# Pair maps turned whole, outputs in two bursts, and one mixing step of six on GpSimd

## The chip, the cores and the metric

The kernel runs on one core of a Trainium2 chip. The metric is the device time of one execution, in microseconds, as the median of several runs. The span of a profiled execution is the time from its first to its last recorded instruction.

## The reference

Patches of an input of 64 x 90 x 750 values become 64 x 46 tokens of 192 channels. Two blocks follow, each an attention and a layer of experts, all with a residual around a layer norm. The change touches the second attention alone, cut here to what matters (B = 64, T = 46, H = 12 heads of 16):

```python
q, k, v = heads(x @ wq.T + bq), heads(x @ wk.T + bk), heads(x @ wv.T + bv)
attn = einsum('qbld,kbtd->qkblt', q, k) / 192 ** 0.5      # every head of q with every head of k
attn = attn.transpose(2, 0, 1, 3, 4).reshape(B, 144, T, T)
a = relu(gconv1x1(attn, w1, b1, 12))                      # first:  12 -> 8 maps for each head
a = gconv1x1(a, w2, b2, 12)                               # second: 8 -> 1
a = relu(gconv1x1(a, w3, b3, 12))                         # third:  1 -> 4
a = gconv1x1(a, w4, b4, 12)                               # fourth: 4 -> 1
ctx = einsum('bhlt,hbtd->blhd', a, v)
```

## The kernel before

The tokens are worked on in 8 groups of 8 batches, 368 tokens each. Two heads make a pair. Six pairs lie as maps of 110 partitions: the first head of a pair on partitions 0 to 45, the second on 64 to 109; along the free dimension are the 8 batches of 46 tokens. The first mixing step is folded into the keys: projections `keys4` (four of them, for pairs 0 to 3) and `keys2` (two, for pairs 4 and 5) give mixed keys, and the matmuls `four_pairs` (8 a group) and `two_pairs` (4 a group) give the maps in two double banks `psS`.

ACT keeps them with a relu (`relu4`, L1066, and `relu2`, L1073). DVE makes the second mixing step of a pair in eight dependent instructions (`second`, L1148 and L1151), ACT the third in four (`third`, L1082), and DVE the fourth in four (`fourth`, L1163 and L1166). `turn` (L946, L947) turns the resulting maps, two pairs at a time and each half by itself, ACT keeps them as `aT` (`keep_turned`, L1057), `outputs` (L957) multiplies them with the values, DVE copies the result (`keep_outputs`, L1173), `turn_back` (L966, L967) turns it to token rows, and `add_outputs` (L1182) adds it to the residual stream. `values` (L905) and `queries` (L875) are projections too.

The order on each engine is written out by hand. Everything but the maps goes through a ring of two double banks, whose users are numbered by the list `order`: a user waits until the one two places ahead has been copied out. Steps of group i - 1 are laid between those of group i. The maps `maps4` have one buffer, so `relu4(i, 0)` waits for `second` of group i - 1, and `second(i, 0)` for `relu4(i, 7)`. `fine` (the third step's result) has two buffers, `amap` (the fourth's) four.

Of the kernel before, what the change touches and what calls it, by code (L numbers as in the profile page):

```python
# [26 lines left out]
C = 192  # L27
# [32 lines left out]
class Tower:  # L60
# [684 lines left out]
    def attention1_loads(self, scope):  # L745
# [4 lines left out]
        wv = sb("wv", [97, 2, 2, PAIRS, HD])  # L750
# [11 lines left out]
        def start(sp):  # L762
# [5 lines left out]
            bv = inp["L1_attn_bv"].rearrange("(a p h d) -> a h p d", a=1, h=2, d=HD)  # L768
            for h in range(2):
                sp.dma_start(wv[96:97, 1, h, :, :], bv[:, h, :, :]).then_inc(rows_in, 16)  # L770
# [26 lines left out]
    def attention1(self, loaded):  # L797
# [8 lines left out]
        PAIR45 = O1 * 128  # L806
        wq, wv = loaded[2][0:2]
        with ExitStack() as ctx:
# [8 lines left out]
            v = sb("v", [LP, GB, PAIRS, 2, HD])  # L817
# [3 lines left out]
            self.attention1_weights(loaded, kmixT, wide, sel, bias4, bias2, qm, v, half_scaled, ring, [psS[u][:, 0, :] for u in range(2)])  # L821
# [8 lines left out]
            aT = [sb(f"aT{t}", [LP, 2, GT]) for t in range(3)]  # L830
# [7 lines left out]
            amap_step, amap_made, aT_made, oT_made = sem("amap_step"), sem("amap_made"), sem("aT_made"), sem("oT_made")  # L838
# [5 lines left out]
            for i in range(G):  # L844
                order += [("k2", i, 0), ("k2", i, 1)] + ([("turn", i - 1, 1), ("turn", i - 1, 2)] if i else [])
                more = i + 1 < G
                order += [("k4", i + 1, 0), ("k4", i + 1, 1)] if more else []
                order += [("out", i - 1)] if i else []
                order += [("k4", i + 1, 2)] if more else []
                order += [("back", i - 1)] if i else []  # L850
                order += [("v", i)]
                order += [("k4", i + 1, 3), ("q", i + 1)] if more else []
                order += [("turn", i, 0)]
            order += [("turn", G - 1, 1), ("turn", G - 1, 2), ("out", G - 1), ("back", G - 1)]
# [4 lines left out]
            def slot(*name):  # L859
                return number[name] % 2, number[name] // 2  # L860

            @block.tensor
            def _(pe):
# [34 lines left out]
                def values(i):  # L898
                    bank, done = free_slot("v", i)
                    for b in range(GB):  # L900
                        at = GT * i + N * b
                        for k in range(2):
                            r = CA + k
                            for h in range(2):
                                mm = pe.matmul(bank[64 * h:64 * h + N, b // 4, 96 * (b % 4):96 * (b % 4) + 96],  # L905
                                               xT[k][0:r, at:at + N], wv[0:r, k, h, :, :], start=(k == 0), stop=(k == 1))
                    mm.then_inc(done, 1)
# [32 lines left out]
                def turn(i, t):  # L940
                    pe.wait_ge(amap_made, PAIRS * i + 2 * t + 2)
                    bank, done = free_slot("turn", i, t)
                    for j in range(2):
                        a = amap[(PAIRS * i + 2 * t + j) % 4]
                        for b in range(GB):
# [4 lines left out]
                def outputs(i):  # L950
                    pe.wait_ge(aT_made, 3 * i + 3)
                    pe.wait_ge(v_made, 4 * i + 4)
                    bank, done = free_slot("out", i)
                    for b in range(GB):
                        for p in range(PAIRS):
                            at = 32 * (p % 4)
                            mm = pe.matmul(bank[at:at + 32, p // 4, N * b:N * b + N], v[:, b, p, :, :],  # L957
                                           aT[p // 2][:, p % 2, N * b:N * b + N], start=True, stop=True)
                    mm.then_inc(done, 1)

                def turn_back(i):
                    pe.wait_ge(oT_made, 2 * i + 2)
# [10 lines left out]
                for i in range(G):  # L973
# [4 lines left out]
                    keys2(i, 0)  # L978
                    four_pairs(i, 1)
                    four_pairs(i, 2)  # L980
                    keys2(i, 1)
                    four_pairs(i, 3)
                    four_pairs(i, 4)
                    if i:
                        turn(i - 1, 1)
                    four_pairs(i, 5)
                    four_pairs(i, 6)
                    four_pairs(i, 7)
                    pe.wait_ge(k2_made, 2 * i + 2)
                    if i:  # L990
                        turn(i - 1, 2)
                    two_pairs(i, 0)
                    if more:
                        keys4(i + 1, 0)
                    two_pairs(i, 1)
                    if more:
                        keys4(i + 1, 1)
                    two_pairs(i, 2)
                    if i:
                        outputs(i - 1)  # L1000
# [3 lines left out]
                    if i:  # L1004
                        turn_back(i - 1)
                    values(i)
# [3 lines left out]
                    turn(i, 0)  # L1010
                turn(G - 1, 1)
                turn(G - 1, 2)
                outputs(G - 1)
# [3 lines left out]
            def _(act):  # L1017
# [27 lines left out]
                def keep_values(i):  # L1045
                    bank, release = full_slot("v", i)
                    for m in range(2):
                        for h in range(2):
                            rows = slice(64 * h, 64 * h + N)
                            act.activation(v[rows, 4 * m:4 * m + 4, :, h, :],  # L1050
                                           bank[rows, m, 0:384].rearrange("n (b p d) -> n b p d", b=4, d=HD), ACT.Copy).then_inc(v_made, 1)
                    act.wait_ge(v_made, 4 * i + 4)
                    act.sem_inc(release, 1)

                def keep_turned(i, t):
                    bank, release = full_slot("turn", i, t)
                    act.activation(aT[t][:, :, :], bank[0:LP, :, 0:GT], ACT.Copy).then_inc(aT_made, 1)  # L1057
                    act.wait_ge(aT_made, 3 * i + t + 1)
                    act.sem_inc(release, 1)

                def relu4(i, b):
                    for u in range(2):
                        if b == 0 and u == 0 and i:
                            act.wait_ge(mid_made, PAIRS * (i - 1) + 4)
# [11 lines left out]
                def third(i, p):  # L1076
                    n = PAIRS * i + p
                    act.wait_ge(mid_made, n + 1)
                    if n >= 2:
                        act.wait_ge(amap_made, n - 1)  # L1080
# [7 lines left out]
                for i in range(G):  # L1088
                    more = i + 1 < G
                    relu4(i, 0)  # L1090
                    keep_keys2(i, 0)
                    relu4(i, 1)
                    relu4(i, 2)
                    if i:
                        third(i - 1, 4)
                    keep_keys2(i, 1)
                    relu4(i, 3)
                    relu4(i, 4)
                    if i:
                        keep_turned(i - 1, 1)  # L1100
                        third(i - 1, 5)
                    for b in (5, 6, 7):
                        relu4(i, b)
                    if i:
                        keep_turned(i - 1, 2)
                    relu2(i, 0)
                    if more:
                        keep_keys4(i + 1, 0)
                    relu2(i, 1)
                    third(i, 0)  # L1110
                    if more:
                        keep_keys4(i + 1, 1)
                    relu2(i, 2)
                    if more:
                        keep_keys4(i + 1, 2)
                    third(i, 1)
                    relu2(i, 3)
                    keep_values(i)
# [4 lines left out]
                    keep_turned(i, 0)  # L1123
                    third(i, 3)
                third(G - 1, 4)
                keep_turned(G - 1, 1)
                third(G - 1, 5)
                keep_turned(G - 1, 2)

            @block.vector  # L1130
            def _(dve):
# [23 lines left out]
                def fourth(i, p):  # L1155
# [3 lines left out]
                    if n >= 4:  # L1159
                        dve.wait_ge(aT_made, (n - 4) // 2 + 1)  # L1160
                    for j in range(O3):
                        if j == 0:
                            ins = dve.tensor_scalar(out, f[:, 0, :], const(p, W4), const(p, B4), ALU.mult, ALU.add)  # L1163
                        else:
                            dve.wait_ge(amap_step, (O3 - 1) * n + j)
# [4 lines left out]
                def keep_outputs(i):  # L1170
                    bank, release = full_slot("out", i)
# [13 lines left out]
                for i in range(G):  # L1185
                    second(i, 0)
                    second(i, 1)
                    fourth(i, 0)
                    if i:
                        keep_outputs(i - 1)  # L1190
                    second(i, 2)
                    fourth(i, 1)
                    if i:
                        add_outputs(i - 1)
# [4 lines left out]
                    second(i, 5)  # L1199
                    fourth(i, 4)  # L1200
                    fourth(i, 5)
                keep_outputs(G - 1)
                add_outputs(G - 1)

    def attention1_weights(self, loaded, kmixT, wide, sel, bias4, bias2, qm, v, half_scaled, ring, psT):
# [7 lines left out]
        with ExitStack() as ctx:  # L1213
# [18 lines left out]
            def _(pool):  # L1232
                pool.memset(v[:, :, :, :, :], 0.0).then_inc(zeroed, 1)
# [4 lines left out]
            def _(pe):  # L1238
                pe.wait_ge(w_in, 16 * 5)
                pe.wait_ge(rows_in, 64)  # L1240
# [872 lines left out]
```

## Time and profile before

| | us |
|---|---|
| median of 3 runs | 1886.72 |
| the runs | 1872.94 to 1894.58 |
| the profiled execution | 1882.67 |
| its span | 1880.9 |
| from the first `relu4` of group 0 to the end of the last `add_outputs` | 821.46 to 1464.18 |

Times in the rows are us from the span's start. Engines: PE is TensorE's matmul part, DVE VectorE, ACT ScalarE, POOL GpSimd. In a timeline, neighbouring instructions of one line are merged, with their count; a bracket gives the idle time before them and what ended it. In the windows stand the stretch, its length, the busy time (and instructions) of PE, PE's weight loads, DVE, ACT and POOL, the granted clock of PE as a share of full speed, the DMA engines' share and GB/s.

### The profile page before, as it was taken

The page shows a single profiled execution, that of the slowest core. Times are in us where ns is not written, and L with a number is a line of the kernel's source. Part 1 is how long each engine was busy: PE and PEld are TensorE (multiplying, and loading weights), DVE is VectorE, ACT ScalarE, POOL GpSimd, SP SyncE. Part 2 cuts the span into 40 slices and gives each one's busy share as a digit, 9 for nine tenths or more (in the row PEclk, how much of TensorE's full clock was granted, in tenths as well). Part 3 has the DMA queues.
Part 4 walks back from the last instruction along what each step waited for, and adds up shares of the span by engine and source line. Part 5 has one row for each costly group of instructions (what it writes and reads, how often), then busy time and mean ns, then how long its engine had stood idle before and what let it go on. Part 6 is the DMA issues. An engine that isn't in the chain of part 4 may idle for free. (4 is left out here: it accounts for less than half of the span.)

```text
span 1880.9 us, 29346 instructions
## 1 busy us (share of the span) xinstructions
PE 1527.9 (81%) x10553; PEld 1167.9 (62%) x10554; DVE 838.3 (45%) x1842; ACT 649.4 (35%) x1111; POOL 205.2 (11%) x230
## 2 busy tenths in 40 slices
PE   7996999999861997489889899888986606999990
PEld 7995666666650997345545455554544606999990
DVE  5323454546451332507445563654646534333333
ACT  4432222223221221446454454555553203222220
POOL 2221000000004001400000000000000056000046
PEclk9997677759655999588667675876765557999995
DMA  9500000000061111100000000000000882111123
GB/s 227 136 24 13 1 0 0 0 0 0 1 168 53 35 39 45 41 1 1 1 1 1 1 1 0 1 1 1 1 1 1 216 277 70 41 40 40 40 82 99
DMA packets 71093, 79.92 MB, mean 42 GB/s; under 512 B 7265, under 2 KB 60195, under 8 KB 71012
## 3 DMA queue, kind: packets, MB, share of 16 engines
q1 hardware_dynamic: 64102, 65.28, 12.5%
q0 software_dynamic: 6912, 13.58, 2.4%
q8 instruction: 52, 0.85, 0.2%
q14 instruction: 27, 0.22, 0.0%
HBM read 49.04 MB, written 29.79 MB: 42 GB/s over the span
## 5 line engine op out<-in xcount | busy, mean ns | idle before, releaser
L1151 DVE SCALAR_TENSOR_TENSOR a_mid<-a_maps,a_conv_wide,a_mid 110x368 f32<-110x368 f32 x336 | 202.2, 602 | 11.9
L1813 PE MATMUL ffn_ps_y<-ffn_w,ffn_hidT 128*128 x948 | 167.8, 327 | 3.3 <-DVE ffn_hidT L1882 3.2
L1856 ACT ACTIVATE ffn_hid<-ffn_ps_hid 128x768 f32<-128x768 f32 x79 | 64.1, 811 | 303.7 <-PE ffn_ps_hid L1796 303.7
L1813 PEld LDWEIGHTS ffn_ps_y<-ffn_w,ffn_hidT 128*128 128x128 f32 x948 | 152.7, 190 | 4.0 <-issue 4.0
L947 PE MATMUL a_ps_ring<-ident,a_amap 46*46 46x46 f32 x768 | 138.0, 279 | 0.0
L220 PE MATMUL tok_ps_y<-tok_wT,tok_x_spread 96*128 96x192 f32 (+1 forms) x768 | 130.9, 330 | 0.0
L220 PEld LDWEIGHTS tok_ps_y<-tok_wT,tok_x_spread 96*128 96x128 f32 (+1 forms) x768 | 126.6, 189 | 0.0
L884 PE MATMUL a_ps_ring<-x_all,a_kmixT 96*128 96x368 f32 (+1 forms) x256 | 111.1, 589 | 15.5 <-DVE h_rows L1182 15.5
L1783 PE MATMUL ffn_ps_x_turned<-ident,ffn_x_tile 128*96 128x128 f32 x158 | 31.6, 282 | 109.0 <-DVE ffn_w_low L1897 107.1
L1082 ACT ACTIVATE a_fine<-a_mid,a_conv_wide 110x368 f32<-110x368 f32 x192 | 117.4, 684 | 5.9 <-ACT a_aT L1057 3.1
L1796 PE MATMUL ffn_ps_hid<-ffn_w_high,ffn_xt_low 96*128 (+1 forms) x316 | 117.2, 371 | 0.4 <-issue 0.3
L1163 DVE TENSOR_SCALAR a_amap<-a_fine,a_conv_wide 110x368 f32<-110x368 f32 x48 | 22.5, 469 | 207.5 <-ACT a_fine L1082 207.5
L1066 ACT ACTIVATE a_maps<-a_ps_maps 110x736 f32<-110x736 f32 x128 | 92.9, 777 | 52.4 <-PE a_ps_maps L919 50.9
L946 PE MATMUL a_ps_ring<-ident,a_amap 46*46 46x46 f32 x384 | 97.8, 255 | 15.9 <-DVE a_amap L1166 11.9
L1796 PE MATMUL ffn_ps_hid<-ffn_w_low,ffn_xt_high 96*128 (+1 forms) x316 | 109.4, 346 | 0.0
L1796 PE MATMUL ffn_ps_hid<-ffn_w_high,ffn_xt_high 96*128 (+1 forms) x316 | 108.8, 344 | 0.0
L947 PEld LDWEIGHTS a_ps_ring<-ident,a_amap 46*46 46x46 f32 x768 | 81.1, 156 | 30.2
L501 PE MATMUL a_ring<-a_kT,a_q_masked 96*92 96x46 f32 x768 | 90.9, 304 | 8.4 <-DVE h_rows L735 5.0
L501 PEld LDWEIGHTS a_ring<-a_kT,a_q_masked 96*92 96x92 f32 x768 | 88.5, 209 | 13.1 <-issue 7.4
L605 ACT ACTIVATE a_pT<-a_turn 46x276 f32<-46x276 f32 x128 | 49.2, 392 | 131.6 <-PE a_turn L515 131.5
L1877 DVE TENSOR_TENSOR ffn_xt_low<-ffn_ps_x_turned,ffn_xt_high 96x256 fp32r<-96x256 f32 x79 | 33.3, 421 | 134.4 <-ACT ffn_xt_high L1851 134.4
L884 PEld LDWEIGHTS a_ps_ring<-x_all,a_kmixT 96*128 96x128 f32 (+1 forms) x256 | 57.2, 234 | 56.3 <-issue 22.5
(274 smaller groups left out, 2636.5 us busy)
## 6 DMA issues: line engine op xcount, KB each, us to landing
tok_x_chunk<-in_x SPq DMA_DIRECT2D x32, 517.5 KB, 8.0
ffn_x_tile<-ffn_sorted_x SPq DMA_DIRECT2D x79, 96.0 KB, 1.9
ffn_sorted_y<-ffn_y SPq DMA_DIRECT2D x79, 96.0 KB, 1.6
ffn_sorted_x<-zeros SPq DMA_DIRECT2D x1, 5088.0 KB, 18.6
ffn_sorted_y<-zeros SPq DMA_DIRECT2D x1, 5088.0 KB, 25.4
ffn_w<-in_L_ffn_W SPq DMA_DIRECT2D x2, 2304.0 KB
ffn_w<-in_L_ffn_W SPq DMA_DIRECT2D x8, 576.0 KB
ffn_sorted_x<-zeros SPq DMA_DIRECT2D x1, 2496.0 KB, 10.3
```

Of the source, the lines that this page charges most:

```text
L220: mm = pe.matmul(psY[j % 2][0:r, 0:C], spread[s][:, p, at:at + r], wT[:, p, :], start=(p == 0), stop=(p == PATCH - 1))
L501: mm = pe.matmul(ring[s][0:NN, j, N * pr:N * pr + N], qm[:, pr // 3, pr % 3, b, :], kT[:, pr // 3, N * b:N * b + N], start=True, stop=True)
L605: act.activation(pT[k][b % 2][0:N, :, :].rearrange("n r m -> n (r m)"), psT[k][0:N, 0:3 * NN], ACT.Copy)\
L884: mm = pe.matmul(bank[:, j, 0:GT], kmixT[k][0:r, 128 * (2 * n + j):128 * (2 * n + j) + 128], xT[k][0:r, GT * i:GT * i + GT], start=(k == 0 ...
L946: pe.transpose(bank[0:N, j, N * b:N * b + N], a[0:N, b, :], self.ident[0:N, 0:N])
L947: mm = pe.matmul(bank[64:LP, j, N * b:N * b + N], a[64:LP, b, :], self.ident[64:LP, 64:LP], start=True, stop=True)
L1066: act.activation(maps4[:, 2 * u:2 * u + 2, b, :], psS[u][0:LP, :, 0:MN], ACT.Relu).then_inc(maps_kept[u], 1)
L1082: act.activation(fine[n % 2][:, j, :], mid[n % 2][:, :, :].rearrange("m b n -> m (b n)"), ACT.Relu, bias=const(p, B3 + j), scale=const(p, ...
L1151: ins = dve.scalar_tensor_tensor(out=mid[n % 2][:, :, :], in0=m, scalar=const(p, W2 + o), in1=mid[n % 2][:, :, :], op0=ALU.mult, op1=ALU.add)
L1796: mm = pe.matmul(psH[s][:, half, 0:F // 2], x[s][0:r, k, :], w[k][0:r, :, :].rearrange("c e f -> c (e f)")[:, bass.ds(e * F + half * (F // ...
L1813: mm = pe.matmul(psY[:, s, 0:C], hidT[:, q, :], w2[:, :, :, :].rearrange("p e q c -> p (e q c)")[:, bass.ds(e * (FC * C) + q * C, C)], sta ...
L1856: act.activation(hid[s][:, :].rearrange("p (a f) -> p a f", a=2), psH[s][:, :, 0:F // 2], func).then_inc(h_kept[s], 1)
```

## The change

- `turn` takes one pair: one transpose of 110 columns for each batch turns both halves at once, and the result lies on 46 partitions. There are six turns a group and four `aT` buffers in place of three turns and three buffers.
- The values lie on 46 partitions for both heads of a pair: `values` comes in two parts, each matmul is 192 columns wide, and the zeros that filled the other half's rows are gone, with the memset of them.
- `outputs` comes in two bursts, pairs 0 to 3 and pairs 4 and 5. Its matmuls have 92 columns: each head's rows with both heads' maps. `keep_outputs` picks the right half of each with two masked instructions (the first times a mask, the second adding the other half times its mask), once for each burst.
- The lists of all engines and the ring's order are rearranged: `keys2` now stands behind all `four_pairs`, the turns of pairs 2 to 5 and the first burst of group i - 1 between the `four_pairs` of group i and right behind them, the turns of pairs 0 and 1 at the end of their own group.
- GpSimd makes `fourth(i, 1)`, in seven instructions in place of DVE's four. PE, and ACT for `third(i, 3)`, wait for it there.
- `keep_turned` waits for the burst of outputs that read its buffer last, `keep_values` for the second burst of the group before, and `relu4(i, 0)` waits for two pairs of `second` ahead of each of its two halves in place of four ahead of the first.

```diff
-                def turn(i, t):
-                    pe.wait_ge(amap_made, PAIRS * i + 2 * t + 2)
-                    bank, done = free_slot("turn", i, t)
-                    for j in range(2):
-                        a = amap[(PAIRS * i + 2 * t + j) % 4]
-                        for b in range(GB):
-                            pe.transpose(bank[0:N, j, N * b:N * b + N], a[0:N, b, :], self.ident[0:N, 0:N])
-                            mm = pe.matmul(bank[64:LP, j, N * b:N * b + N], a[64:LP, b, :], self.ident[64:LP, 64:LP], start=True, stop=True)
+                def turn(i, p):
+                    n = PAIRS * i + p
+                    wait_amap(pe, n)
+                    bank, done = free_slot("turn", i, p)
+                    for b in range(GB):
+                        at = 128 * (b % 4)
+                        mm = pe.transpose(bank[0:N, b // 4, at:at + LP], amap[n % 4][:, b, :], self.ident[0:LP, 0:LP])
...
+            @block.gpsimd
+            def _(pool):
+                def fourth(i, p):
+                    n = PAIRS * i + p
+                    f, out = fine[n % 2], amap[n % 4][:, :, :].rearrange("m b n -> m (b n)")
+                    pool.wait_ge(fine_made, O3 * (n + 1))
+                    if n >= 4:
+                        pool.wait_ge(aT_made, n - 3)
+                    pool.tensor_scalar(out, f[:, 0, :], const(p, W4), const(p, B4), ALU.mult, ALU.add).then_inc(pool_first, 1)
+                    for j in range(1, O3):
+                        pool.tensor_scalar(f[:, j, :], f[:, j, :], const(p, W4 + j), None, ALU.mult).then_inc(pool_step, 1)
...
+                        pool.tensor_tensor(out, out, f[:, j, :], ALU.add).then_inc(pool_sum if j < O3 - 1 else amap_pool, 1)
...
+                    if n >= 4:
+                        s, uses = slot("out", (n - 4) // PAIRS, 0 if (n - 4) % PAIRS < 4 else 1)
+                        act.wait_ge(full[s], uses + 1)
...
-                    for m, rows in ((0, 128), (1, 64)):
-                        dve.tensor_copy(oT[0:rows, m, :], bank[0:rows, m, 0:GT]).then_inc(oT_made, 1)
-                    dve.wait_ge(oT_made, 2 * i + 2)
...
+                    dve.tensor_scalar(out, half(0), self.half_mask[0:rows, 0:1], None, ALU.mult).then_inc(oT_step, 1)
+                    dve.wait_ge(oT_step, 4 * i + 2 * m + 1)
+                    dve.scalar_tensor_tensor(out=out, in0=half(1), scalar=self.half_mask[0:rows, 1:2], in1=out, op0=ALU.mult, op1=ALU.add)\
+                       .then_inc(oT_step, 1)
```

The new lists for group i, where steps in [ ] are of group i - 1 and steps in ( ) of group i + 1:

```
PE:   four 0 1 [turn 2] four 2 3 4 [turn 3] four 5 6 [outputs 0] four 7 [turn 4] keys2 0
      [turn 5] keys2 1 [outputs 1] (keys4 0) two 0 [turn_back] (keys4 1) two 1 turn 0 two 2
      values 0 1 (keys4 2) two 3 (keys4 3) (queries) turn 1
ACT:  [third 3] relu4 0 1 [kept turn 2] relu4 2 3 [third 4] relu4 4 [kept turn 3] relu4 5
      [third 5] relu4 6 7 [kept turn 4] keys2 0 [kept turn 5] keys2 1 (keys4 0) relu2 0 third 0
      (keys4 1) relu2 1 third 1 kept turn 0 relu2 2 values 0 1 (keys4 2) relu2 3 (keys4 3)
      (queries) third 2 kept turn 1
DVE:  second 0 [keep_outputs 1] second 1 fourth 0 [add_outputs] second 2 3 fourth 2 second 4
      fourth 3 second 5 keep_outputs 0 fourth 4 5
POOL: fourth 1
```

## Rows read from the trace of the kernel before

**Rows 1.** Windows: group 0, six steady groups, and the last group with the tail.

```profile
821.46:878.36 56.90, 50.67 (x347) 27.91 (x348) 28.15 (x50) 35.82 (x53) 0.00 (x0) 0.80 0.00 1
878.36:1359.28 480.92, 426.52 (x3253) 249.96 (x3252) 256.80 (x456) 252.12 (x380) 0.00 (x0) 0.71 0.00 1
1359.28:1464.18 104.90, 76.79 (x686) 47.95 (x685) 57.72 (x104) 43.65 (x68) 0.00 (x0) 0.60 0.00 1
```

**Rows 2.** Waits of PE in the six steady groups: us, times, longest.

```profile
PE a_ps_maps L916 <- ACT a_maps L1066: 37.2, 34, 2.4
PE a_ps_ring L884 <- DVE h_rows L1182: 15.5, 6, 2.6
```

**Rows 3.** Timeline of PE in a steady group: start, us, what.

```profile
1071.09 0.27 PE L946 MATMUL a_ps_ring<-ident,a_amap 46*46 46x46 f32 x1
...
1079.28 0.56 PE L930 MATMUL a_ps_maps<-a_bias,a_bias_sel 32*110 32x368 bf16 x4
...
1080.99 4.63 PE L884 MATMUL a_ps_ring<-x_all,a_kmixT 96*128 96x368 f32 x8
...
1086.47 2.75 PE L884 MATMUL a_ps_ring<-x_all,a_kmixT 96*128 96x368 f32 x8
1089.15 0.37 PE L930 MATMUL a_ps_maps<-a_bias,a_bias_sel 32*110 32x368 bf16 x4
...
1090.07 1.51 PE L957 MATMUL a_ps_ring<-a_aT,a_v 110*32 110x46 f32 x96
...
1095.10 0.33 PE L966 MATMUL a_ps_ring<-ident,a_oT 128*128 128x128 f32 x1
...
1096.47 2.87 PE L905 MATMUL a_ps_ring<-a_wv,x_all 96*46 96x96 f32 x64
1101.93 5.27 PE L884 MATMUL a_ps_ring<-x_all,a_kmixT 96*128 96x368 f32 x8 [2.58 <-DVE h_rows L1182]
```

**Rows 4.** Timeline of PE elsewhere: two transposes and matmuls in `embed`, outputs in the tail.

```profile
101.31 0.38 PE L230 MATMUL tok_ps_x<-ident,tok_normed 128*96 128x128 f32 x2
101.53 4.71 PE L220 MATMUL tok_ps_y<-tok_wT,tok_x_spread 96*128 96x192 f32 x28
...
1457.42 2.67 PE L957 MATMUL a_ps_ring<-a_aT,a_v 110*32 110x46 f32 x96 [0.87 <-ACT a_aT L1057]
```

**Rows 5.** Timeline of ACT in a steady group.

```profile
1071.01 1.46 ACT L1066 ACTIVATE a_maps<-a_ps_maps 110x736 f32<-110x736 f32 x2 [1.68 <-PE a_ps_maps L919]
...
1110.53 1.64 ACT L1026 ACTIVATE a_q_masked<-a_ps_ring,a_half_scaled 128x736 f32<-128x736 f32 x2 [2.51 <-PE a_ps_ring L875]
1112.35 2.45 ACT L1082 ACTIVATE a_fine<-a_mid,a_conv_wide 110x368 f32<-110x368 f32 x4 [0.18 <-ACT a_q_masked L1026]
1116.58 0.78 ACT L1057 ACTIVATE a_aT<-a_ps_ring 110x736 f32<-110x736 f32 x1 [1.78 <-PE a_ps_ring L947]
1117.54 2.45 ACT L1082 ACTIVATE a_fine<-a_mid,a_conv_wide 110x368 f32<-110x368 f32 x4 [0.18 <-ACT a_aT L1057]
```

**Rows 6.** Timeline of DVE in the same group.

```profile
1092.70 0.97 DVE L1173 COPY a_oT<-a_ps_ring 128x368 f32<-128x368 f32 x2
1093.92 0.47 DVE L1148 TENSOR_SCALAR a_mid<-a_maps,a_conv_wide 110x368 f32<-110x368 f32 x1 [0.25 <-DVE a_oT L1173]
...
1098.77 0.47 DVE L1163 TENSOR_SCALAR a_amap<-a_fine,a_conv_wide 110x368 f32<-110x368 f32 x1
...
1101.06 0.81 DVE L1182 TENSOR_TENSOR h_rows<-h_rows,a_ps_ring 128x384 f32<-128x384 f32 x2
```

**Rows 7.** Timeline of GpSimd: `embed`'s arithmetic, and a copy of the first attention.

```profile
59.10 2.01 POOL L192 TENSOR_SCALAR tok_normed<-h_rows,tok_moment,tok_inv 112x192 f32<-112x192 f32 x1 [3.36 <-DVE tok_inv L269]
64.52 1.01 POOL L192 TENSOR_SCALAR tok_normed<-h_rows,tok_moment,tok_inv 128x192 f32<-128x192 f32 x1 [3.41 <-DVE tok_inv L269]
...
229.46 0.93 POOL L451 COPY a_xg<-x_all 96x368 f32 x2 [43.55 <-ACT a_v L591]
```

**Rows 8.** Timeline of DVE in `embed`, beside the first of rows 7.

```profile
59.38 1.53 DVE L254 COPY tok_x_spread<-tok_x_chunk 96x1472 f32<-96x1472 f32 x1
```

More of the change, by code:

```diff
@@ L829, in attention1 @@
             amap = [sb(f"amap{s}", [LP, GB, N]) for s in range(4)]
[L830 removed]
+            aT = [sb(f"aT{t}", [N, GB, 2, N]) for t in range(4)]
             oT = sb("oT", [128, 2, GT])
@@ L896, in keys2, with values @@
                     mm.then_inc(done, 1)
-                def values(i):
-                    bank, done = free_slot("v", i)
-                    for b in range(GB):
+                def values(i, n):
+                    bank, done = free_slot("v", i, n)
+                    for b in range(4 * n, 4 * n + 4):
                         at = GT * i + N * b
@@ L954, in outputs @@
+                def outputs(i, m):
+                    pairs = range(4) if m == 0 else range(4, PAIRS)
+                    pe.wait_ge(aT_made, PAIRS * i + pairs[-1] + 1)
+                    pe.wait_ge(v_made, 2 * i + 2)
+                    bank, done = free_slot("out", i, m)
                     for b in range(GB):
-                        for p in range(PAIRS):
+                        for p in pairs:
                             at = 32 * (p % 4)
-                            mm = pe.matmul(bank[at:at + 32, p // 4, N * b:N * b + N], v[:, b, p, :, :],
-                                           aT[p // 2][:, p % 2, N * b:N * b + N], start=True, stop=True)
+                            mm = pe.matmul(bank[at:at + 32, b // 4, 128 * (b % 4):128 * (b % 4) + NN], v[:, b, 32 * p:32 * p + 32],
+                                           aT[(PAIRS * i + p) % 4][:, b, :, :], start=True, stop=True)
@@ L1009, in _ @@
                         queries(i + 1)
[L1010 to L1013, printed above, removed]
+                    turn(i, 1)
+                for p in (2, 3):
+                    turn(G - 1, p)
+                outputs(G - 1, 0)
+                for p in (4, 5):
+                    turn(G - 1, p)
+                outputs(G - 1, 1)
                 turn_back(G - 1)
@@ L1043, in keep_keys2, with keep_values, keep_turned @@
                     act.sem_inc(release, 1)
[L1045 to L1052, printed above, removed]
-                    act.sem_inc(release, 1)
[L1055 to L1058, printed above, removed]
+                def keep_values(i, n):
+                    bank, release = full_slot("v", i, n)
+                    if i and n == 0:
+                        s, uses = slot("out", i - 1, 1)
+                        act.wait_ge(full[s], uses + 1)
+                    act.activation(v[:, 4 * n:4 * n + 4, :].rearrange("n (m b) c -> n m (b c)", m=2), bank[0:N, :, 0:2 * C], ACT.Copy)\
+                       .then_inc(v_made, 1)
+                    act.wait_ge(v_made, 2 * i + n + 1)
+                    act.sem_inc(release, 1)
+                def keep_turned(i, p):
+                    n = PAIRS * i + p
+                    bank, release = full_slot("turn", i, p)
+                    if n >= 4:
+                        s, uses = slot("out", (n - 4) // PAIRS, 0 if (n - 4) % PAIRS < 4 else 1)
+                        act.wait_ge(full[s], uses + 1)
+                    act.activation(aT[n % 4][:, :, :, :].rearrange("n b h l -> n (b h) l"),
+                                   bank[0:N, :, :].rearrange("n m (x l) -> n (m x) l", l=64)[:, :, 0:N], ACT.Copy).then_inc(aT_made, 1)
+                    act.wait_ge(aT_made, n + 1)
                     act.sem_inc(release, 1)
@@ L1189, in _ @@
                     if i:
-                        keep_outputs(i - 1)
+                        add_outputs(i - 1)
                     second(i, 2)
-                    fourth(i, 1)
-                    if i:
-                        add_outputs(i - 1)
                     second(i, 3)
```

174 lines of the change are left out of this document (106 added, 68 removed).

## The prediction

> **What bounds the kernel now.** I read the windows of the three parts of the changed stage first, then who waits for whom in its six steady groups, then the engines' timelines through one group. The whole change lies in the second attention (`attention1`), some 643 us of a span of 1880.9 us; what stands before and behind is touched only by one memset and one bias row fewer. From the first `relu4` of group 0 to that of group 1 pass 56.9 us, the six steady groups take 480.9 us (80.15 each), and the last group with its tail takes 104.9 us [rows 1]. In the steady groups PE is busy 426.5 of 480.9 us, while DVE and ACT are busy 257 and 252: about half. So PE's written order is the bound. What it waits for in them is small: 37.2 us for `relu4` to free the map banks, 15.5 us for `add_outputs` on DVE (six times 2.6) [rows 2]. The granted clock is 0.71 on average [rows 1], a mix of the two levels: the same key projection takes 2.75 us at 2.4 GHz (2.68 to the next start), and 4.63 where it stands behind a turn, the clock rising only within it [rows 3]. The reader is to see that the largest single block on PE is the turn: 8.19 us at the low level [rows 3], three times a group: up to 25 us of 80.
>
> **The change part by part.**
>
> *Turns.* Of 144 PE instructions a group 48 are left: one transpose of 110 columns for each of 8 batches and 6 pairs. The nearest row is a pair of 128-column transposes in the embedding, 0.22 us for two at the high level, so 0.11 each and by columns 0.095 here [rows 4]; eight make 0.76 us, and I take twice that, 1.5, at the low level. The upper bound is `turn_back`, whose six transposes of two alternating shapes take 1.37 us, 0.23 each [rows 3]: 1.8 us for eight. A group's six turns thus cost 4.6 to 9 us where three cost up to 25.
>
> *Values.* They lose the packing of two halves side by side: 64 matmuls of 96 columns in 2.87 us [rows 3] become 32 of 192. Matmuls of 192 columns take 4.54/28 = 0.162 us each [rows 4], so 5.2 us: +2.4, and +5 more if the clock is low there.
>
> *Outputs.* 96 instructions stay, with 92 columns in place of 46. Now 1.51 us at the high level [rows 3], 2.67 at the low one [rows 4]; twice the columns bound the two bursts at 2.5 to 5.3 us together. I take 1.3 for each: +1.1.
>
> *ACT.* Six kept turns of 736 elements in place of three: +3 x 0.96 [rows 5]; two value copies in place of four, about -0.4. It has the room.
>
> *DVE.* One `fourth` less (2.29), and outputs kept in four instructions that mix two halves in place of two copies (0.97 [rows 6]): about 1.4 for each burst, +1.8. Near zero, and DVE is not the bound.
>
> *GpSimd.* The seven instructions of `fourth(i, 1)` are not in the trace. From below, its copies of 368 elements take 0.93/2 = 0.47 us: 3.3 for seven. From above, its only arithmetic with per-row scalars takes 1.01 us for 192 elements, by length 1.93 for 368: 13.5 us for seven [rows 7]. Beside a DVE copy the same instruction took 2.01 [rows 7, 8]: 27 us if each of the seven were doubled so. I take 13.5, since that row is the nearest in kind. What waits for the result is PE at `turn(i, 1)`, the last item of the group, and ACT at `third(i, 3)`, which needs the `fine` buffer back.
>
> *The contention.* The row shows that GpSimd paid for the overlap; the DVE copy, begun 0.28 us later, ended after 1.53 us [rows 7, 8]. So I take 0 for DVE. The other end would be that DVE is held for each whole GpSimd instruction: 13.5 us a group. In the steady groups even that would change nothing, since in the walk below `second(i, 3)` ends at 58 and `third(i, 3)` needs it at 72; the tail's loss is allowed for there. The Trainium skill (SBUF — State Buffer, Who interferes with whom) says that whoever issues first keeps the shared port pair for its whole instruction, and counts DVE instructions with two SBUF inputs, such as `second`'s, among those that contend: it is for the other end. The trace does not agree in the one overlap that it has, where the later starter was not held until the first had ended.
>
> *The order, walked through once.* I set 0 at the first `relu4` of a steady group and split the period in three.
>
> First part, `relu4(0)` to `turn(i-1, 4)`. ACT has eight pairs of `relu4` (1.46), two `third` (2.45) and two kept turns (0.96): 18.5 us. Three times nothing stands between two `relu4`, and ACT waits 1.68 for PE [rows 5]: 23.5. PE, at the low level, needs 8 x 1.71 (as for a `two_pairs` [rows 3]) + 2 x 1.5 + 2.5 = 19.2, beside it. But `turn(i-1, 4)` needs `fourth(i-1, 4)`, which now stands on DVE behind `keep_outputs(i-1, 0)`, and that waits for the first burst, at about 21: 21 + 1.4 + 2.3. So 25 us.
>
> Second part, from there to the end of `queries`. PE's work at the high level: seven projections 18.8, four `two_pairs` 3.7, the second burst 1.3, `turn_back` 1.4, values 5.2, three turns 2.3: 32.7. The clock comes up only during the first projection, as it does now [rows 3]: +0.75 for the turn and +2.5 for the projection. `keep_outputs(i-1, 1)` stands behind `second(i, 0)` and holds `second(i, 1)`, `fourth(i, 0)` and `add_outputs(i-1)`; PE's `turn(i, 0)` needs the last two, which by my walk end at 48.3, with `second` 4.85, `fourth` 2.29 and `add_outputs` 0.8 [rows 6], while PE is there at 46: a wait of 2.3. It is the wait of today in another place (2.58 now, and the projection behind it took 5.27 us [rows 3]), so 2.2 more for a low clock behind it. With 1 us for hand-overs: 41.4. ACT's kept turns and values newly wait for a burst of outputs, with `relu4` and `relu2` queued behind them; the bursts end at 21 and 37.5, the waits come at 26 and 53, so they cost nothing unless a burst is that late.
>
> Third part, queries to the next `relu4`: `keep_queries` 1.82, `third` 2.45, the kept turn 0.96, `third` 2.45 and some 0.1 of starts [rows 5]: 7.8.
>
> Sum 74.2 against 80.15: -6 a group, -36 for six. GpSimd starts when `third(i, 1)` ends, at 50, and must be done 18 us later, at 68; 13.5 us fit. Group 0 loses: its projections no longer fill the gaps between the `relu4`, and it waits 2.9 us for `fourth(0, 0)`; I get 62 against 56.9, +5. In the tail DVE's chain ends it: `second(7, 0)` can start at 27, then six `second`, five `fourth`, two `keep_outputs` and one wait of 5 bring it to 78, and turn, kept turn, burst, keep, `turn_back` and add to 87, against 104.9. With up to 10 us lost to GpSimd I take -14. The removed memset and bias row lie in the weight stage and cost or give nothing I can price above 1 us.
>
> Total: -36 + 5 - 14 = -45 against the profiled execution's 1882.67 us: **1838 us**. That execution lies 4 us under the median of 1886.72, and the three runs spread over 1.15%, so about 1% is what a measurement can tell from no change.
>
> **The rivals.**
>
> *GpSimd ends late.* If it gets nothing done while DVE runs `second(i, 2)` and `second(i, 3)` (10 us), 23.5 us pass, 5.3 too many; PE waits at `turn(i, 1)`: +32 in the steady groups, +10 in the tail: 1880. For: the doubled row [rows 7]. Against: DVE is idle behind `second(i, 3)`. It decides from 18 us on; at 27 us it gives 1838 + 53 + 10 = 1901.
>
> *Slower: the clock stays low in the second part.* Each us of high-level work done at the low level costs one more. If the stretch from the values to the queries, some 15 us, ran low, the period would grow by 12.8 (2.2 is counted): +77, 1915. From 7.5 us a group on, the gain is gone. For: a clock that now falls behind short waits. Against: the values run high today, behind `turn_back` [rows 3].
>
> *Each pure turn pulls the clock down.* The three turns of the second part would each put the projection behind them at some 5.2 in place of 2.7 us: +7.5 a group, 1883. Against: the six transposes of `turn_back` are followed by values at the high level, so 1.4 us of them did not pull it down [rows 3]. The Trainium skill (TensorE: Matmul & The Clock Gate, Part 4) says that transposes do not engage the full clock, which is for this rival.
>
> *The saved PE time turns into waits.* If the hand-overs cost 5 us more a group than the 1 that I gave them, 1868.
>
> *More gain.* High clock through the second part (-2.2), a lighter first part bound by ACT's 18.5 plus its waits (-3): -5.5 a group, 1805.
>
> **How the numbers follow.** Forecast 0.57 (1838); late GpSimd 0.16 (1880, at worst 1901); low clock from the values on 0.06 (1915); clock behind turns 0.04 (1883); waits 0.08 (1868); more gain 0.09 (1805). The range must leave out no more than 2 in 10: from 1795, a little under the best case, to 1885, over late GpSimd and the waits; the upper bounds of the three turns (+3) and the outputs (+2.7) of a second part, +34 in all (1872), lie within it. Faster by over 1% (under 1868): the forecast, the better case, half of the waits and the mildest of the late cases, 0.72. Within 1%: 0.17. Slower by over 1% (above 1905): the low clock, and GpSimd when it is later still and holds DVE too, 0.11.
>
> **What would show it.** The new profile should have: turns of eight transposes in 0.8 to 1.5 us; values in about 5.2; a period of 70 to 78 us between the first `relu4` of two groups; PE waiting some 2 us before `turn(i, 0)` and 2 before `turn(i-1, 4)`; `fourth(i, 1)` on GpSimd within 18 us of `third(i, 1)` and no wait of PE at `turn(i, 1)`; group 0 longer by some 5 us and the tail shorter by 8 to 18. The prediction is wrong if PE waits at `turn(i, 1)`, if `second` on DVE stretches beyond 4.85 beside GpSimd, or if the projections of the second part take over 4 us after the first.

## The result, and the profile after

The changed kernel takes 1825.9 us (median of 4 runs, 1822.8 to 1829.8) beside 1885.6 for the kernel before: ratio 0.969, 95% interval 0.963 to 0.975. The forecast was 1838, its range 1795 to 1885. The profiled execution took 1823.83 us, 58.8 less than that of before.

The windows of the changed stage, cut as in [rows 1] (six steady groups, group 0, last group with the tail; the columns are the same):

```profile
886.41:1316.61 430.20, 344.44 (x2484) 204.15 (x2484) 267.74 (x445) 262.51 (x386) 51.04 (x42) 0.79 0.00 1
823.55:886.41 62.86, 48.13 (x280) 25.65 (x280) 26.24 (x42) 36.14 (x52) 8.59 (x7) 0.80 0.00 1
1316.61:1406.37 89.76, 58.58 (x496) 37.08 (x496) 62.68 (x107) 46.95 (x71) 8.10 (x7) 0.65 0.00 1
```

The six steady groups lost 50.7 us (71.70 each in place of 80.15), group 0 grew by 6.0, the last group with the tail lost 15.1: together -59.9, so the whole difference lies in this stage. PE is busy 82 us less in the steady groups, but they are only 51 shorter: PE's idle time went from 54.4 to 85.8 us. Where, the waits of PE in these groups say (us, times, longest; compare [rows 2]):

```profile
PE a_ps_maps L926 <- ACT a_maps L1091: 49.5, 30, 5.6
PE a_ps_ring L956 <- DVE a_amap L1226: 13.8, 6, 2.6
PE a_ps_ring L956 <- DVE h_rows L1247: 13.3, 6, 2.2
```

PE through one steady group, from `turn(i-1, 4)` on (as [rows 3]; the group runs from 1029.90 to 1101.57):

```profile
1055.24 1.66 PE L956 MATMUL a_ps_ring<-ident,a_amap 110*46 110x110 f32 x8 [2.25 <-DVE a_amap L1226]
1056.69 4.04 PE L905 MATMUL a_ps_ring<-x_all,a_kmixT 96*128 96x368 f32 x8
1060.58 0.92 PE L956 MATMUL a_ps_ring<-ident,a_amap 110*46 110x110 f32 x8
1061.66 2.75 PE L905 MATMUL a_ps_ring<-x_all,a_kmixT 96*128 96x368 f32 x8 [0.17 <-ACTq L1063]
1064.34 1.46 PE L967 MATMUL a_ps_ring<-a_aT,a_v 46*32 46x92 f32 x32
...
1076.57 1.63 PE L956 MATMUL a_ps_ring<-ident,a_amap 110*46 110x110 f32 x8 [2.22 <-DVE h_rows L1247]
1078.14 0.56 PE L940 MATMUL a_ps_maps<-a_bias,a_bias_sel 32*110 32x368 bf16 x4
...
1079.85 5.46 PE L915 MATMUL a_ps_ring<-a_wv,x_all 96*46 96x192 f32 x32
1085.25 2.75 PE L895 MATMUL a_ps_ring<-x_all,a_kmixT 96*128 96x368 f32 x8
...
1093.91 0.92 PE L956 MATMUL a_ps_ring<-ident,a_amap 110*46 110x110 f32 x8
...
1102.38 1.22 PE L926 MATMUL a_ps_maps<-a_bias,a_bias_sel 32*110 32x368 bf16 x4 [5.59 <-ACT a_maps L1091]
```

A turn of one pair takes 0.92 us at the high level and 1.6 at the low one. Both forecast waits are there, 2.25 before `turn(i-1, 4)` and 2.22 before `turn(i, 0)`, and a long one stands at the border: 5.59 us between the first and the second block of four pairs. There the granted clock falls, as three windows of that gap show (the second number is PE's busy time, the last but two the clock, 1.00 at the high level and 0.50 at the low one):

```profile
1096.00:1098.00 2.00, 0.79 (x12) 0.18 (x8) 0.00 (x0) 2.00 (x4) 0.00 (x0) 1.00 0.00 0
1098.00:1100.00 2.00, 0.00 (x0) 0.00 (x0) 1.52 (x3) 1.83 (x4) 0.00 (x0) 1.00 0.00 0
1100.00:1102.00 2.00, 0.00 (x0) 0.00 (x0) 1.89 (x5) 2.00 (x4) 0.00 (x0) 0.61 0.00 0
```

GpSimd's `fourth(i, 1)` in that group (the nearest rows of before were [rows 7]), and VectorE beside it:

```profile
1078.30 0.95 POOL L1176 TENSOR_SCALAR a_amap<-a_fine,a_conv_wide 110x368 f32<-110x368 f32 x1 [62.86 <-ACT a_fine L1107]
1079.22 4.21 POOL L1178 TENSOR_SCALAR a_fine<-a_fine,a_conv_wide 110x368 f32<-110x368 f32 x3
1083.40 3.68 POOL L1184 TENSOR_TENSOR a_amap<-a_amap,a_fine 110x368 f32<-110x368 f32 x3
```

```profile
1076.85 5.08 DVE L1211 SCALAR_TENSOR_TENSOR a_mid<-a_maps,a_conv_wide,a_mid 110x368 f32<-110x368 f32 x7
1081.85 0.53 DVE L1208 TENSOR_SCALAR a_mid<-a_maps,a_conv_wide 110x368 f32<-110x368 f32 x1
1082.41 6.35 DVE L1211 SCALAR_TENSOR_TENSOR a_mid<-a_maps,a_conv_wide,a_mid 110x368 f32<-110x368 f32 x7
```

8.8 us, done at 1087.1, and PE takes the map at 1093.91: not late. Beside it the seven long instructions of `second` take 5.08 and 6.35 us.

### The profile page after: what moved, and what is told of

Read it like the earlier page. It is cut to its first block and busy times, and to the rows that moved or that the text cites. A ratio compares the mean times of both kernels' runs of the same rounds, so it can differ in the third digit from the quotient of the medians.

```text
span 1822.1 us, 27505 instructions
## 1 busy us (share of the span) xinstructions
PE 1423.5 (78%) x9529; PEld 1107.9 (61%) x9530; DVE 852.3 (47%) x1826; ACT 663.5 (36%) x1119; POOL 271.6 (15%) x285
## 5 line engine op out<-in xcount | busy, mean ns | idle before, releaser
L1211 DVE SCALAR_TENSOR_TENSOR a_mid<-a_maps,a_conv_wide,a_mid 110x368 f32<-110x368 f32 x336 | 221.7, 660 | 11.9
L926 PE MATMUL a_ps_maps<-a_bias,a_bias_sel 32*110 32x368 bf16 x256 | 52.5, 499 | 74.4 <-ACT a_maps L1091 63.5
L956 PE MATMUL a_ps_ring<-ident,a_amap 110*46 110x110 f32 x384 | 67.7, 344 | 52.7 <-DVE a_amap L1226 39.4
L956 PEld LDWEIGHTS a_ps_ring<-ident,a_amap 110*46 110x46 f32 x384 | 48.0, 135 | 87.9 <-DVE a_amap L1226 64.2
L926 PEld LDWEIGHTS a_ps_maps<-a_bias,a_bias_sel 32*110 32x110 bf16 x256 | 16.6, 151 | 125.3 <-ACT a_maps L1091 111.0
L929 PE MATMUL a_ps_maps<-a_keys,a_q_masked 32*110 32x368 f32 x512 | 91.9, 727 | 0.0
L687 DVE TENSOR_REDUCE a_top<-a_ring 92x12 f32<-92x552 f32 x32 | 23.3, 729 | 145.3 <-PE a_turn L515 97.6
```

The source lines that it names most:

```text
L926: pe.matmul(psS[u][0:LP, r % 2, 0:MN], sel[rows, 0:LP], bias4[rows, :, :], start=True, stop=False)
L929: mm = pe.matmul(psS[r // 2][0:LP, r % 2, 0:MN], qm[rows, 0, b, 0:LP], k4[rows, b, :, :], start=False, stop=True)
L956: mm = pe.transpose(bank[0:N, b // 4, at:at + LP], amap[n % 4][:, b, :], self.ident[0:LP, 0:LP])
L1211: ins = dve.scalar_tensor_tensor(out=mid[n % 2][:, :, :], in0=m, scalar=const(p, W2 + o), in1=mid[n % 2][:, :, :], op0=ALU.mult, op1=ALU.add)
```

## The experiments

My theory: PE's written order is the bound, the smaller work on it makes the gain, and GpSimd's part makes none. Rivals: the gain is GpSimd's; it is the new order's; or PE is no longer the bound. "Period" is the mean of the six steady groups. Ratios are to the kernel before, on the same chip.

**Without GpSimd.** `fourth(i, 1)` back on VectorE:

```diff
-        BY_POOL, BY_DVE = (1,), (0, 2, 3, 4, 5)
+        BY_POOL, BY_DVE = (), (0, 1, 2, 3, 4, 5)
                     second(i, 2)
+                    fourth(i, 1)
                     second(i, 3)
```

> The fourth step of pair 1 goes back to VectorE, behind second(i, 2); everything else stays as in the changed kernel. My theory: GpSimd's part gave nothing, because VectorE isn't what the ends of the groups wait for in the new order and because its overlap with GpSimd cost VectorE about as much (2.65 us a group) as it saved (2.29 us): period of a steady group 71.7 +- 0.4, total about 1826, within 0.5% of the changed kernel; second(i, 2) falls from 5.1 back to 4.4 us. Rival, the saving on VectorE is part of the gain: 8 groups of 2.3 us come back, period near 74, total about 1844. If VectorE gets the 2.65 us back and they are on the path, it could even be faster, by up to 0.4 us a group.

Measured: 1814.7 us, ratio 0.971 (0.964 to 0.979); period 71.66, group 0 65.78 (+2.9), tail 89.75. That the median lies 11 us under the changed kernel's is not this edit's doing: the profiled execution reached the stage 10.0 us sooner, in code that no edit touched, and the stage itself took 2.7 us longer. VectorE in a steady group:

```profile
1069.52 4.43 DVE L1211 SCALAR_TENSOR_TENSOR a_mid<-a_maps,a_conv_wide,a_mid 110x368 f32<-110x368 f32 x7
...
1076.66 4.43 DVE L1211 SCALAR_TENSOR_TENSOR a_mid<-a_maps,a_conv_wide,a_mid 110x368 f32<-110x368 f32 x7
```

Both `second` are back at 4.43, so the overlap cost 0.65 + 1.92, with the `TENSOR_SCALAR` some 2.6 us a group. Period and tail don't change. The 2.9 us of group 0 are no wait either: the same 280 PE instructions were busy 51.3 us in place of 48.1, at a clock of 0.76 in place of 0.80, and PE's idle time was equal (14.5 and 14.7 us). So GpSimd's part is worth nothing that these runs show.

**The old order.** The lists of PE, ACT, VectorE and the ring as in the kernel before, the new operations in them, with buffers that this order needs:

```diff
-            amap = [sb(f"amap{s}", [LP, GB, N]) for s in range(4)]
-            aT = [sb(f"aT{t}", [N, GB, 2, N]) for t in range(4)]
+            amap = [sb(f"amap{s}", [LP, GB, N]) for s in range(3)]
+            aT = [sb(f"aT{t}", [N, GB, 2, N]) for t in range(6)]
```

> The new operations (pair maps turned whole, outputs in two bursts) in the order of the lists of the kernel before, with the fourth step of pair 1 on VectorE, a buffer aT for each of the six pairs, and three amap in place of four. My theory: PE is the bound and the smaller PE work makes the gain wherever it stands, so a steady period of 68 to 75 us and a total of 1800 to 1850. Rival, the order makes the gain, and the new operations in the old order only turn PE's work into waits: period 78 to 82, total within 1.5% of the kernel before (1860 to 1900).

Measured: 1797.4 us, ratio 0.960 (0.953 to 0.967); period 68.48, group 0 57.45, tail 90.52. The operations alone make all of the gain, and in the old order they make more. The windows of the six groups, this kernel and then the one without GpSimd in the new order:

```profile
879.16:1290.03 410.87, 326.98 (x2484) 190.54 (x2484) 265.20 (x469) 262.53 (x385) 0.00 (x0) 0.86 0.00 1
```

```profile
879.36:1309.29 429.93, 344.63 (x2484) 204.48 (x2484) 265.02 (x469) 262.35 (x385) 0.00 (x0) 0.79 0.00 1
```

The same 2484 instructions keep PE busy 17.7 us less in the old order, at a clock of 0.86 in place of 0.79, and PE's idle time is nearly equal (83.9 and 85.3). So the new order costs 19.1 us in the steady groups, 17.7 of them through the clock, and 8.3 in group 0, 5.5 of them PE's idle time. That the other buffer counts (three `amap`, six `aT`) play no part is not shown.

**Turns doubled.** Each transpose of a turn issued twice, to the same place:

```diff
+                        pe.transpose(bank[0:N, b // 4, at:at + LP], amap[n % 4][:, b, :], self.ident[0:LP, 0:LP])
                         mm = pe.transpose(bank[0:N, b // 4, at:at + LP], amap[n % 4][:, b, :], self.ident[0:LP, 0:LP])
```

> Each transpose of a turn is issued twice (16 in place of 8 for a pair map, the second writes the same place). My theory: PE's work in line with it sets the period, so what the second eight take (0.8 to 1.5 us each, six turns a group) comes on top, less what the waits ahead of turn(i-1, 4) and turn(i, 0) and the waits of the eight maps take in: +3 to +6 us a group, period 75 to 78, total 1850 to 1874. Rival, PE isn't the bound any more, the waits for ScalarE (49.5 us of PE in the six groups) swallow it: period up by less than 1 us, total under 1835.

Measured: 1828.9 us, ratio 0.976 (0.970 to 0.981); period 72.59. The rival's number, but not for its reason:

```profile
890.73:1326.25 435.52, 351.60 (x2772) 221.98 (x2772) 267.73 (x445) 262.36 (x385) 51.01 (x42) 0.86 0.00 1
```

The clock rose from 0.79 to 0.86, and 288 more instructions made PE busy only 7.2 us longer; PE's idle time, which was to swallow them, stayed nearly the same (83.9 and 85.8 us). To see whether the clock gives this back, only the two turns in the first part were doubled (16 instructions a group):

```diff
-                        mm = pe.transpose(...)
+                        for _ in range(2 if p in (2, 3) else 1):
+                            mm = pe.transpose(...)
```

> Only turn(i-1, 2) and turn(i-1, 3), the two in the first part of a group, issue each transpose twice. With all six doubled, the first part took 22.6 us in place of 24.5, and the granted clock was 1.00 over most of 1113 to 1127 where the changed kernel's showed mostly 0.50. My theory: more PE work in these gaps brings the clock back sooner, and PE's saved time is more than the added work: first part 22 to 24 us, second part as before (38.7), period 69 to 71.5, total 1805 to 1825, so added work costs nothing or gains. Rival, the clock in the doubled run came from the doubled turn(i, 1) or from elsewhere: the first part takes the 0.8 to 1.5 us of each doubled turn on top, period 73 to 74.5, total 1840 to 1850.

Measured: 1825.2 us, ratio 0.974 (0.967 to 0.981); period 71.67, with groups of 71 and 72.4 us by turns. Two windows of one of the shorter groups, the first part and the second:

```profile
1028.08:1051.59 23.51, 16.86 (x180) 9.13 (x180) 14.17 (x26) 17.08 (x27) 0.00 (x0) 0.79 0.00 1
1051.59:1091.34 39.75, 37.36 (x231) 23.62 (x231) 27.44 (x44) 19.43 (x28) 8.50 (x7) 0.88 0.00 1
```

In the changed kernel these are 25.3 us at 0.57 and 38.7 at 0.90. With more work the first part of this group is 1.8 us shorter and the second 1.1 longer; in the groups between, the first takes 25.8 us at 0.70 and the second 38.9 at 0.90. Over all six the first part is 0.7 us shorter and the second 0.6 longer. Added work was free in the steady groups, as my theory had it (the tail, at 92.60 us, is 2.8 longer); a gain it was not, so the period lies just above the range I gave.

**GpSimd late.** Ahead of its `fourth` in each group:

```diff
+                    for d in range(12):
+                        if i or d:
+                            pool.wait_ge(idled, 12 * i + d)
+                        pool.memset(idle[:, :], 0.0).then_inc(idled, 1)
```

> Twelve memsets of 110x1280 stand ahead of GpSimd's fourth step in each group (no result of the kernel changes). By the memsets of the trace (128x2048 took 1.81 us, 96x1536 took 1.38 us) one takes about 1.15 us, the twelve 13.8 us, so pair 1's map would be made at about 1100.9 on the time scale of the profiled steady group, where turn(i, 1) could start as late as about 1096.7 without delay. My theory (the step ended 8 to 10 us ahead of its deadline): 4 to 5 us a group late, period about 76, total about 1860. Rival, pair 1's map isn't awaited in that stretch by anything on the path: no change, period 71.7, total about 1826. What the memsets themselves do to VectorE is seen in the duration of second(i, 2) and second(i, 3).

Measured: 1858.7 us, ratio 0.992 (0.989 to 0.995); period 75.26 (+3.6). GpSimd in a group, and what PE waited for in six:

```profile
1090.75 14.69 POOL L1179 MEMSET a_idle<- 110x1280 f32 x12 [52.58 <-ACT a_fine L1108]
1105.44 0.64 POOL L1181 TENSOR_SCALAR a_amap<-a_fine,a_conv_wide 110x368 f32<-110x368 f32 x1
1106.06 3.56 POOL L1183 TENSOR_SCALAR a_fine<-a_fine,a_conv_wide 110x368 f32<-110x368 f32 x3
1109.59 3.17 POOL L1189 TENSOR_TENSOR a_amap<-a_amap,a_fine 110x368 f32<-110x368 f32 x3
```

```profile
PE a_ps_ring L957 <- POOL a_amap L1189: 37.6, 6, 6.5
PE a_ps_maps L927 <- ACT a_maps L1092: 33.9, 38, 2.4
```

The map is ready 12.3 us later in its group (69.5 after the first `relu4` in place of 57.2), and 3.6 of these reach the period: the deadline lies 8.7 us behind GpSimd's end in the changed kernel. My theory of the deadline holds. Of PE's new wait of 6.3 us a group 2.6 are taken out of its wait for ACT.

**The three waits that the change left.** On ACT the two `third` at the border go ahead:

```diff
+                    third(i, 2)
                     if more:
                         keep_keys4(i + 1, 2)
                     relu2(i, 3)
                     if more:
                         keep_keys4(i + 1, 3)
+                        third(i, 3)
                         keep_queries(i + 1)
-                    third(i, 2)
```

(and the old place of `third(i, 3)`, ahead of the next group's `relu4`, goes.)

> On ScalarE, third(i, 2) stands ahead of keep_keys4(i+1, 2), and third(i, 3) ahead of keep_queries(i+1), so that the stretch between the end of the queries and the next group's first relu4 (7.66 us in the steady group, of which two thirds take 2.45 us each) holds keep_queries and keep_turned(i, 1) alone. My theory: the border is on the path of every group, so the period falls by 3 to 4.5 us, more if PE's clock no longer falls in the shorter gap (PE waits 5.6 us there now, behind the first four-pair block): 67 to 69 us, total 1795 to 1808. Rival, the thirds only move their time: they wait there for second(i, 2) and second(i, 3) and hold up the keeping of the keys and so PE by as much: period within 1 us of 71.7.

Measured: 1797.3 us, ratio 0.960 (0.953 to 0.968); period 68.31, at a clock of 0.77: the 3.4 us are waiting time, and the clock did not rise.

On PE, with the ring's order to match, and on ACT `keep_values(i, 0)` ahead of `keep_turned(i, 0)`:

```diff
                     two_pairs(i, 0)
-                    if i:
-                        turn_back(i - 1)
                     if more:
                         keys4(i + 1, 1)
+                    if i:
+                        turn_back(i - 1)
                     two_pairs(i, 1)
+                    values(i, 0)
                     turn(i, 0)
                     two_pairs(i, 2)
-                    values(i, 0)
                     values(i, 1)
```

> On PE, turn(i, 0) stands behind the first half of the values, and turn_back behind keys4(i+1, 1); everything else as in the changed kernel. My theory: the wait of 2.2 us a group ahead of turn(i, 0) is filled by values and the 1.5 us of the slow pure turn and slow two-pair block behind it go too: second part 35 to 36.7 us, period 68 to 70, total 1798 to 1812. Rival, the wait moves with turn_back or to the next handover of the ring: period within 1 us of 71.7.

Measured: 1807.1 us, ratio 0.962 (0.957 to 0.967); period 68.48: as forecast.

Both, and VectorE's `fourth(i, 4)` ahead of `keep_outputs(i, 0)`:

> Three moves together: the thirds ahead as in the run of them alone; VectorE's fourth(i, 4) ahead of keep_outputs(i, 0), so that turn(i-1, 4) doesn't wait for it (2.3 us a group in PE's waits); and turn(i, 0) behind the first half of the values, turn_back behind the second keys4, so that PE needn't wait there for add_outputs (2.2 us a group). My theory: the three waits lie one after the other on PE's path, so the savings add up to 7 to 10 us a group: period 62 to 65, total 1755 to 1780. Rival, what one move saves the next stretch takes back (ScalarE's 43.8 us and VectorE's 44.6 us a group stand close behind PE's 57.4): period 66 to 69, no better than the thirds alone by more than 2 us.

Measured: **1749.5 us, ratio 0.935 (0.928 to 0.941)**; period 60.77, below the 62 to 65 of my theory, tail 83.73. Its six groups, and the waits left in them:

```profile
870.80:1235.43 364.63, 322.18 (x2484) 189.61 (x2484) 267.64 (x445) 260.90 (x384) 51.48 (x42) 0.85 0.00 1
```

```profile
PE a_ps_maps L926 <- ACT a_maps L1091: 28.7, 45, 1.1
PE a_ps_maps L926 <- ACT a_q_masked L1046: 10.7, 6, 1.8
```

The waits for `a_amap` and `h_rows` are gone, the 5.6 us at the border too. Of the 10.9 us a group, 7.2 are PE's idle time (85.8 to 42.5 us in six groups) and 3.7 its busy time, at a clock of 0.85 in place of 0.79. The two single moves gave 3.4 and 3.2; the remaining 4.3 are more than the 2.3 of the third wait, which was not run by itself. They lie mostly in the first part, 22.0 us on average in place of 25.5 with PE's move alone: 22.9 in the two groups whose first part still ran at a clock of 0.57, and 19.7 to 22.3 in the four where it ran at 0.68 to 0.90. So some 2.5 us are the wait, and the rest goes with the clock.

**GpSimd and the doubled turns in the faster version.** The edits as above, on top of the three moves.

> The three moves together, and the fourth step of pair 1 back on VectorE. The question is whether GpSimd's part is worth something once the groups are shorter (60.8 us, VectorE busy 44.6 of them). My theory: VectorE still has room (it waits 8.6 us a group for outputs alone), so the same within 0.5 us a group: period 60.3 to 61.3, total 1742 to 1757. Rival, at this period VectorE's chain is close: the 2.3 us come back in every group, period 63, total about 1765.

Measured: 1749.3 us, ratio 0.931 (0.927 to 0.935); period 61.86, above my range of 60.3 to 61.3. Group by group: 63.06, 62.12, 61.08, 61.96, 61.00, 61.92, beside 60.31, 58.65, 60.95, 61.86, 60.98, 61.89 with GpSimd. From the third steady group on they agree within 0.13 us. The first two differ in their first parts, 24.1 and 23.2 us at a clock of 0.52 and 0.57, beside 22.3 and 19.7 at 0.68 and 0.90; what set the clock there stays open. The total doesn't differ: GpSimd's part is worth nothing measurable here either.

> The three moves together, and turn(i-1, 2) and turn(i-1, 3) issue each transpose twice, as in the run of that alone, where the first part of the group took 23.5 in place of 25.3 us and the second gave 1.1 back. Theory, the clock: in the version with the three moves the first part of a group still runs mostly at the lower clock (blocks of four pairs 2.4 us apart), and more work in it raises it: period 59.5 to 61, total 1735 to 1752. Rival, with the shorter waits the added 1.6 to 3 us of work are on the path: period 62 to 63.5, total 1759 to 1771.

Measured: 1751.3 us, ratio 0.932 (0.928 to 0.937); period 61.80, between the two forecasts: 16 more instructions a group are again free from the third steady group on (61.35 us on average, beside 61.42), and again no gain; the first two groups were longer, 64.26 and 61.11.

## Why the prediction was right, and where its terms were off

The forecast of 1838 lay 12 us above the measured median, and the -45 us of its sum 14 us short of the -58.8 of the profiled executions. By its steps:

- *PE's order is the bound; the smaller work on it makes the gain.* Right, and shown: the new operations alone, in the old order, gave 0.960; a map that PE had to wait for cost 3.6 us a group, and each of two waits taken off PE's path gave 3.2 to 3.4. Which of the operations gave how much was not run apart.
- *Turns, values, outputs.* 0.92 and 1.6 us for a turn (forecast 0.76 and 1.5), values 5.40 from 1079.85 to 1085.25 (5.2), bursts 2.6 at the low level (2.5 in the walk) and 1.4 at the high one (1.3). Right within 0.2 us each.
- *First part.* 25.3 us (25), PE busy 19.3 of them (19.2), with a wait of 2.25 before `turn(i-1, 4)` (some 2).
- *Second part: the term that was mis-sized.* 38.7 us in place of 41.4. The largest miss is the low clock at its start: I took 0.75 us for `turn(i-1, 4)` and 2.5 for the projection behind it; by the starts in the rows they lost 0.5 (1.45 in place of 0.91) and 1.2 (3.89 in place of 2.68), for the clock rose sooner within the projection. Behind the wait before `turn(i, 0)` I took 2.2 for a projection at the low clock; that turn and the two-pair block behind it ran low and lost 1.5 (1.57 in place of 0.91, 1.71 in place of 0.92), and the values at 1079.85 were high again. The hand-overs, 1 us in the sum, took 0.2. Against these 3 us too many, the turns and the values took 0.6 more than forecast. The wait itself came out as forecast, 2.2 (2.3), though both its ends came some 1.7 us sooner, at 44.5 and 46.5 us (46 and 48.3; the terms named for the latter make only 46.8). Six times 2.7 are 16 us, more than the whole error.
- *Third part.* 7.66 us (7.8), the ScalarE chain that was walked. I did not say that it leaves PE 5.6 us without work, in which the clock falls; the first part behind it was costed at the low level all the same.
- *GpSimd.* 8.8 us, between the bounds of 3.3 and 13.5, of which I took the upper: the row of 192 elements was no good measure by length. In the delayed run, where no `second` ran beside it, it took 7.4 us. The deadline was 66 us after the first `relu4` (68).
- *Contention.* I took 0 for VectorE; it is 2.6 us a group, more than the 2.29 that it was relieved of, and off the path as I had argued: `second(i, 3)` ends at 58.9 us and `third(i, 3)` begins at 69.3 (58 and 72). But I had named it a sign of being wrong if `second` stretched beyond 4.85 us beside GpSimd, and it did, to 5.5 and 6.9: this term was wrong, and the total was spared by the room behind it. The rule of the Trainium skill (SBUF — State Buffer, Who interferes with whom) that a VectorE instruction with two SBUF inputs contends with a GpSimd instruction that reads SBUF, and not with one that only writes there, agrees with these runs: beside the memsets the two-input instructions of `second` kept their 602 ns. The other end that I built on the page, 13.5 us a group, was far too high.
- *Group 0 and the tail.* +6.0 (5) and -15.1 (-14). For the tail that is luck in part: the walk gave 87 us, so -18, and I held back 4 for GpSimd. GpSimd cost nothing there: without it the tail is as long (89.75 and 89.76). The walk itself was 2.8 us short, mostly in VectorE's chain, which ended at 80.1 us in place of 78 (the terms named for 78 make only 75).

The rivals: late GpSimd did not come, and the delayed run shows by how much it would have had to; a low clock from the values on did not come, nor a slow projection behind each turn (the second `keys2` stands behind a turn and runs at full clock, 2.68 us to the next start). Saved time did turn into waits (PE idle 54.4 to 85.8 us in the six groups), but these were mostly waits whose time the walk had counted: 2.2, 2.3 and the border.

## What to carry to other kernels

A change that makes the work of the bounding engine smaller and rewrites its order at the same time should be run with the old order too: here the operations gave 4.0%, the rewritten order took about 1% of it back, and work moved to another engine gave nothing, since the engine it left was not what anyone waited for. After such a change, read the waits of the bounding engine again: three moves in the written order took another 77 us off this stage (582.8 to 505.9). Judge an order by the granted clock of each stretch as well as by its waits, since the same instructions cost 54.5 or 57.4 us a group by it.

## What was not expected of the hardware

- More work on PE can cost no time: with 16 more transposes a group the period stayed at 71.7, and PE was busy 339.6 us in the six groups in place of 344.4, at a clock of 0.83 in place of 0.79. What makes the clock fall in the first part stays open: with the two `third` ahead the gap of 5.6 us was gone, and the first part ran at 0.57 all the same (the six groups at 0.77). The Trainium skill (TensorE: Matmul & The Clock Gate, Part 4) says that transposes do not engage the full clock; these runs, in which more transposes come with a higher clock, speak against leaving them out of account.
- VectorE and GpSimd hold each other up in part only: the two-input `second` instructions, 602 ns alone, took up to 1186 ns beside GpSimd's arithmetic (most beside its `TENSOR_TENSOR`), whose seven instructions took 8.8 in place of 7.4 us. Twelve memsets of GpSimd (14.69 us) left them at 602, but not the one-input `TENSOR_SCALAR` that opens `second(i, 3)`: it took 0.87 us beside a memset, 0.47 alone.
